# Issuing the weight loads of wk, wv, wo and w13 behind the first half of wq, without waiting for the gathered rows

## The diff under test

The two waits of SyncE on the `gathered` semaphores go. The loads of the first half of wk and of all weights after it are issued right behind the first half of wq. TensorE keeps its own waits for the gathered rows.

```diff
             load_half(0, wq_t, 0)
-            for i in range(TT):
-                sp.wait_ge(gathered[i], 16)
             load_half(1, wk_t, 0)
             load_half(0, wq_t, 1)
             load_half(1, wk_t, 1)
```

## What the kernel has to compute

```python
h = (emb[x] @ W + b) * sqrt(512)                  # x: 8 x 256 token numbers, emb: 12500 x 75
n = layernorm(h)
q, k, v = n @ Wq.T, n @ Wk.T, n @ Wv.T            # 512 x 512 each
# differential attention, 16 heads, two maps of head size 16 each
p1, p2 = softmax(q1 k1^T / 4), softmax(q2 k2^T / 4)
a = (p1 - lambda_full * p2) @ v
h = h + (a * rsqrt(mean(a*a) + eps) * subln * (1 - LAMBDA_INIT)) @ Wo.T
x1, x3 = split(quant(layernorm(h)) @ w13.T)       # 2816 x 512
g = relu(x1)**2 * x3
h = h + quant(rmsnorm(g) * norm_w) @ w2.T         # 512 x 1408
```

## The kernel as it stood

| | |
|---|---|
| median of 3 runs | 124.73 us |
| the profiled execution's own time | 125.94 us |
| its span, slowest core (core 5) | 124.1 us |
| spans of the 8 cores | 119.1 to 124.1 us |
| busy, core 5: TensorE / VectorE / ScalarE / GpSimd | 103.6 / 76.3 / 72.3 / 72.5 us |
| TensorE's first wait (for the centred emb_w): core 5 / core 0 | 9.5 / 6.7 us |
| SyncE's wait for the gathers | 8.3 us, until 10.8 us |
| 768 KB by GpSimd's queue, issue to landing: w_hi / w_hi_a | 20.5 / 7.2 us |

### Its profile

The page is one execution under the profiler, slowest core; times in us unless marked ns, Lnnn a source line. Parts: engine busy times, 40 slices in busy tenths (PEclk is TensorE's granted clock), DMA queues, the critical chain, the costliest instruction groups (busy, mean ns, idle before and its releaser), DMA issues.

```text
span 124.1 us, 2051 instructions; the slowest of 8 cores (119.1 to 124.1 us)
## 1 busy us (share of the span) xinstructions
PE 103.6 (83%) x623; PEld 65.3 (53%) x623; DVE 76.3 (61%) x198; ACT 72.3 (58%) x217; POOL 72.5 (58%) x72
## 2 busy tenths in 40 slices
PE   0009999999999975939969998799999999799990
PEld 0007756464654333423544356354789788786860
DVE  2030062889996999991897899930566458775201
ACT  0401124589969878957669986641267777755500
POOL 2240011021792930999089789999999993994000
PEclk9999999999999999995999999999999999999999
DMA  0570879999999999999999999754000920000202
GB/s 1 74 178 10 207 237 291 257 368 284 303 288 289 306 317 289 328 304 296 279 286 282 266 286 331 238 127 132 0 0 9 335 81 5 0 0 0 84 0 84
DMA packets 14486, 23.13 MB, mean 186 GB/s; under 512 B 1440, under 2 KB 6560, under 8 KB 14476
## 3 DMA queue, kind: packets, MB, share of 16 engines
q1 hardware_dynamic: 9004, 14.25, 39.7%
q0 software_dynamic: 4704, 8.73, 25.8%
q10 hardware_dynamic: 768, 0.03, 0.4%
HBM read 22.48 MB, written 0.52 MB: 185 GB/s over the span
## 4 chain that ended last, share of the span: by engine, by line
PE 48%; DMA 27%; POOL 15%; issue 5%; DVE 3%; SPq 1%; POOLq 0%
DMA w_hi<-w_t 22%; POOL w_lo L334 9%; PE bank L753 5%; DMA emb_w<-tok_b 5%; PE bank L754 5%; PE scores L769 4%; PE bank L673 4%; PE scores L770 4%; PE scores L653 3%; PE scores L753 3%; PE scores L754 3%; PE scores L697 3%; PE scores L737 2%; POOL k_split L328 2%; PE bank L762 1%
## 5 line engine op out<-in xcount | busy, mean ns | idle before, releaser
L334 POOL TENSOR_TENSOR w_lo<-w,w_hi 128x512 fp32r<-128x512 f32 (+1 forms) x24 | 27.9, 1183 | 7.3 <-DMA w_hi<-w_t 7.3
L401 ACT ACTIVATE probs<-scores,neg_max 128x256 f32<-128x256 f32 x64 | 29.6, 486 | 3.1 <-DVE neg_max L508 2.8
L508 DVE TENSOR_REDUCE neg_max<-scores 128x4 f32<-128x1024 f32 x16 | 19.5, 1221 | 6.0 <-PE scores L697 5.9
L697 PE MATMUL scores<-k_split,q_all 64*128 64x512 f32 x64 | 18.7, 667 | 1.9 <-ACT probs L401 1.9
L519 DVE SCALAR_TENSOR_TENSOR probs<-probs,ratio 128x256 f32<-128x256 f32 x32 | 14.8, 511 | 0.0
L401 ACT ACTIVATION_READ_ACCUMULATOR probs<-scores,neg_max 128x1 f32 x64 | 14.0, 219 | 0.0
L705 PE MATMUL bank<-ident,probs 128*128 128x128 f32 x64 | 10.5, 283 | 2.5 <-DVE probs L519 1.8
L406 ACT ACTIVATE d_t<-bank 128x512 f32<-128x512 f32 x16 | 9.7, 606 | 4.8 <-PE bank L705 4.6
L705 PEld LDWEIGHTS bank<-ident,probs 128*128 128x128 f32 x64 | 7.1, 142 | 8.2 <-issue 5.6
L753 PE MATMUL bank<-w_lo,q_t 128*128 128x512 f32 (+1 forms) x28 | 11.2, 402 | 0.0
L339 POOL TENSOR_TENSOR w_lo<-weights,w_hi_a 128x512 fp32r<-128x512 f32 x8 | 10.9, 1366 | 0.0
(11 more groups left out here) (141 smaller groups left out, 197.5 us busy)
## 6 DMA issues: line engine op xcount, KB each, us to landing
w<-w_t SPq DMA_DIRECT2D x4, 1024.0 KB, 20.2
w_hi<-w_t POOLq DMA_DIRECT2D x4, 1024.0 KB, 16.8
weights<-w_t SPq DMA_DIRECT2D x3, 768.0 KB, 25.1
w<-w_t SPq DMA_DIRECT2D x2, 768.0 KB, 29.0
w_hi<-w_t POOLq DMA_DIRECT2D x2, 768.0 KB, 20.5
w_hi_a<-w_t POOLq DMA_DIRECT2D x2, 768.0 KB, 7.2
weights<-wq_t SPq DMA_DIRECT2D x2, 512.0 KB, 7.5
weights<-wk_t SPq DMA_DIRECT2D x2, 512.0 KB, 7.6
```

Source lines behind the costliest of these rows:

```text
L334: pool.tensor_tensor(low, raw, high.bitcast(F32), ALU.subtract).then_inc(lo_ok, 1)
L401: activation(probs[:, n % SLOTS, a, :], b[0][:, a * T:(a + 1) * T], ACT.Exp, bias=neg_max[:, n, a:a + 1], accum_out=sums[:, n, a:a + 1]).t ...
L508: vec.tensor_reduce(neg_max[:, 2 * n:2 * n + 2, :].rearrange("p u a -> p (u a)"), scores[n % 2][:, :].rearrange("p (a t) -> p a t", a=4), ...
L697: last = matmul(b[s][:, :], q_all[rows, c, y, i * P:(i + 1) * P], k_split[rows, c, :, :].rearrange("p a t -> p (a t)"), start=True, stop=True)
```

## Measured

The edit cost 5.9% of the run time.

The changed kernel takes 133.18 us (median of 4 runs, 131.43 to 134.07) against 124.97 us before (median of 4 runs), 8.2 us more. It was forecast to be 1% faster. Ratios in this document are of the executions in the fast state alone, here 1.059 with a 95% interval of 1.043 to 1.076 or 7.4 us, while medians are over all runs.

The account below looks back on a forecast made before the run. It took TensorE to be held first by emb_w, warm-ups and its job list, later by GpSimd's w_hi wait delaying rms. 124.7 - 1.25 = 123.5 us, gather delay mostly covered by slack; predicted 123.6 us, range 121.6 to 126.6.

Parts of the forecast that it names:

- The change fills that gap: DMA engines, 3.10 us at 9 GB/s while SyncE waits for gathers: filled, so wk, wv, wo, w13 land about 3 us sooner.
- Attention starts no earlier: At the start, TensorE is held by emb_w, its warm-ups and its job list, not by the weights: no gain there.
- A gain of 1.25 us: GpSimd before the scores of pair 11: w_hi 3 us sooner removes the rms power's 1.25 us lateness, carried to the end.
- 3.5 us of slack, which I expect to cover most of it: Gathers land by 10.8 us, TensorE takes them at 14.37 us; this slack should mostly cover their delay from sharing DMA.
- its slow case: Full SyncE queue stretches gathers by 2.8; later one lands near 19 us, TensorE stands 4 to 5 us, about 128 us.
- may come a little later: emb_w load, already in the queue when the weight stream joins: possibly slightly later on a slow core; no size given.

## Review

### Why the prediction was wrong

**The main cause.** The gathers of the embedding rows now share the DMA engines with the whole weight stream and land after 6.4 to 8.8 us instead of 3.2 to 6.2. TensorE has finished its warm-ups by then on 6 of 8 cores. On the slowest it stands 3.9 us in two waits and then works at half rate: its granted clock was 0.50 from 15 to 23 us, 16 matmuls where the fastest core did 36, and attention's first scores came at 27.4 us, on the fastest core at 21.3. Of those 6.1 us only 1.9 are the later second gather (its turn at 14.87 us against about 13.0 us); 4.2 us are the rate. The slowest core of the kernel before had its first scores at 22.9 us, so 4.5 of the 7.7 us between the two slowest spans are lost by there, and 3.2 us behind it. With the second cost below removed alone the kernel still took 132.1 us, and its four slowest cores were those whose embedding matmuls all ran at half rate. With 30 more warm-up matmuls, which keep TensorE at work until the late rows are in, the changed kernel fell from 133.2 to 129.6 us. The kernel before took 130.8 us with the same list instead of 125.0, so that much of the remaining distance is the list's price, or that of the second cost, which it brought to two of its cores.

The Trainium skill, "TensorE: Matmul & The Clock Gate", "What's actually happening", says that the clock is binary, and that idleness puts it back to 1.2 GHz. The slowest and the fastest core agree: 0.50 behind the waits, 1.00 where TensorE did not wait. Four other cores stood 0.4 to 1.5 us in all and stayed at 1.00. The Trainium skill, "DMA: Bandwidth & Descriptors", "Queues, rings and completion order", says that each DMA engine goes round its queues packet by packet. This fits the gathers' delay, from 4.4 us to landing on the slowest core before to 8.5 us on the slowest after, though no run here isolates the order of packets.

**The second cause.** Loads that come early let GpSimd start its w_lo subtractions right behind its three load issues, in one run without a gap. On 7 of 8 cores this caught one of VectorE's mixes of the two softmax maps, which took up to 4.59 us instead of 0.48, and TensorE stood 3.7 us and ran slow behind it. Provoked alone, with undisturbed gathers, by moving the first w_hi load up in the kernel before, it made that kernel 3.3 us slower (128.3 us). With a wait for the mixes in front of the subtractions, or a wait between them, no mix passed 1.5 us. The missing gap is not enough: it stood on all 8 cores in the first two of these three runs, with the long mix on four cores and on none. Taking the long mix out gave only 1.0 us, since TensorE then came sooner to the turn of rms and stood there 1.5 to 2.5 us on every core, behind the second w_hi piece.

The Trainium skill, "SBUF — State Buffer", "Who interferes with whom", says that a VectorE instruction with two SBUF inputs contends with a GpSimd instruction that reads SBUF, and that their shared port pair is an exclusive lock. The mix has two such inputs and it stood, so the trace agrees; it stood across three subtractions of 1.23 us and not one, and only where they followed each other with no wait.

Point by point:

- "The change fills that gap": right. 9 GB/s became 332 GB/s on the core that it was read from.
- "Attention starts no earlier" because the weights are not what TensorE waits for: right as far as it went; it starts later.
- A gain of 1.25 us, since w_hi would come 3 us sooner and the rms power no longer be late: it came on the core that it was read from and is not shown elsewhere. There the second pair of w_lo moved from 49.43 to 45.79 us, the 1.50 us wait of TensorE went, and the core fell from 124.1 to 119.8 us; 1.6 us of that is only its earlier start (rows turned at 12.79 us instead of 14.37). The link that was wrong is that the w_hi piece waited for moves with wv. Only the first piece does; the second is issued behind a job of attention, at 34.89 us before and 33.32 after on this core, and at 39.43 us on the slowest. On the other cores the wait went behind the long mix, which makes TensorE late: with the long mix out it was back, at 1.5 to 2.5 us on all 8.
- "3.5 us of slack, which I expect to cover most of it": this step failed. The slack was that of the slowest core, where emb_w came last and TensorE began its warm-ups at 10.1 us. Elsewhere it began them at 6.8 to 8.8 us and asked for the rows from 10.9 us on; with the gathers in at 9.5 to 10.8 us, when SyncE's wait ends, those cores had 0.8 to 2.2 us. The core with most slack was taken for all, in a kernel timed by its slowest.
- What a wait costs: the forecast priced it at its own length, even in its slow case (TensorE standing 4 to 5 us, 128 us). Measured on the slowest core: 3.9 us of standing, and 4.2 us more of half rate behind it.
- emb_w "may come a little later": it did not; TensorE's first wait was 6.1 to 8.2 us, before 6.3 to 9.5.
- The long mix was not foreseen: what GpSimd would collide with once its loads were early was never asked.

### What to carry to other kernels

Read the slack of a wait on every core, and the smallest decides: the slowest core of a profile is often the one that has most of it. Price a gap of TensorE in front of a busy stretch by both terms, the gap and the matmuls behind it, which may run at half rate. Look up what each load really waits for: the piece that counts may be issued behind another job than the first. And when transfers come earlier, look up what their consumer will then run beside; here it was a run of GpSimd subtractions against a VectorE instruction on the path.

### What the hardware showed that was not expected

- A run of GpSimd tensor_tensor instructions without a wait between them kept one VectorE scalar_tensor_tensor standing for 4.59 us, across three subtractions of 1.23 us; a wait for the end of each one brought the longest down to 1.49 us. A wait in front of the run that was over before the run began did the same. Why some cores escape without either (four of eight with the first w_hi load moved up) stays open.
- The granted clock can miss TensorE's half rate. With GpSimd made to wait for the mixes of the first four pairs, core 0 ran its embedding matmuls in 1.06 us each, against 0.59 us at full rate, while its clock read 1.00 from 10 to 24 us. The duration of a known matmul is the safer sign.
- The length of the wait does not sort the cores: in the same kernel, waits of 1.4 us in all were followed by full rate on core 1 (121.1 us) and 1.6 us by half rate on core 0 (130.3 us). What decides between them was not tested.
